# A transformer layer with windowed attention and a mixture of experts on 8 cores: shared-expert steps placed inside the attention's end, routing split in two, half the expert weights copied to bf16 in HBM

## The chip, the cores and the metric

The kernel runs on one Trainium2 chip, on 8 cores in two dies (cores 0 to 3 and 4 to 7). Every core works on its own 2048 tokens and none exchanges data with another. The metric is the device time in microseconds (us) of the slowest core. Engines are named as in the profile: PE (TensorE matmul; PEld its weight loads), DVE (VectorE), ACT (ScalarE), POOL (GpSimd) and SP (SyncE). POOL issues DMAs on the software queue q0, SP on the hardware queue q1.

## The reference

```
q  = ln(silu(x @ Wq) by head);  k = ln(silu(kv[:, :1024]) by head);  v = silu(kv)[:, 1024:]
wp = silu(x @ Wwin + bwin); width = sigmoid(wp[:16])*8 + 0.5; sharp = sigmoid(wp[16:])*9.5 + 0.5
attn = softmax(scores over 17 neighbours - (1 - sigmoid((width - rel)*sharp)) * 1e4)
x  = layernorm(x + silu((attn . v) @ Wout))
logits = x @ Wr + expert_bias;  top_v, top_i = top_k(logits, 2);  probs = softmax(top_v)
h_e = silu(x @ Wg[e]) * (x @ Wu[e]);  out = sum over the two experts of prob * (h_e @ Wd[e])
out = out + (silu(x @ Sg) * (x @ Su)) @ Sd
x  = layernorm(x + out)
```

E is 1024, with 16 heads of 64, 8 routed experts of width 512 and a shared expert (Sg, Su, Sd) of width 1024. Weights come as float32, matmuls run in bf16.

## The kernel before

Each engine has a program written out by hand, in order (one function per engine: sync, tensor, vector, scalar, gpsimd), and semaphores tie them together. An engine never overtakes its own order, so a waiting instruction holds up all behind it.

**Attention, 0 to about 602 us.** A loop of 27 steps s does 19 query tiles of 112 tokens in a software pipeline: the q, k and v projections while s is below 20, the scores of tile s-4, its softmax one step later (DVE, with a RECIPROCAL of `bden` at L1104), the attention's transposes (L711) and values (L725) one step after that, the output projection (`outproj`, L616), and `turn_of(s)`: one 128-token tile m whose first layer norm is done (`norm_x`, with its rstd from POOL at L1709 and L1710 and the bf16 high part `xhi` from POOL at L1658), which is transposed (`x_turn`, L744) and sent through the router (`router`, L753 to L758). Tiles 11, 12, 13, 14 and 15 have their turn at s = 21, 22, 23, 25 and 26. Scores, probabilities, k tables and norms go through HBM and back on q1 (`scdram`, `awdram`, `ktdram`, `x1dram`, `xbdram`), since the 17-wide band is read with shifted addresses. At s = 20 POOL issues the shared weights SG and SU (8 DMAs, 8 MB of float32, cast to bf16 on the way).

**Shared gate/up, about 602 to 777.** 32 steps k (token block tb = k // 8 of 512 tokens, feature block f = k % 8) of 8 gate matmuls (L824) and 8 up matmuls (L831) with 512 columns each. ACT takes silu of the gate (L1533), DVE multiplies by up into one of three `hsb` buffers (L1211), SP stores it to `hsdram` (L526, L527). Two PSUM pairs alternate with k.

**Routing.** Beside the shared steps. DVE picks the two experts of each token (`pick`, after logits of tile 15), PE counts ranks (`ranks`, after k = 4), DVE works out a slot (`places`, `slot_numbers`), POOL writes token and probability of each slot to `tabdram` by 32 indirect DMAs of 128 entries (L1772), and one DMA brings the table back as `tabi` (L1779), with 39 blocks of 128 slots.

**Expert tiles.** Weights come by POOL as float32 on q0 and are cast to bf16 in the buffer `wall`: gate and up of expert 0, Wd of 0, expert 1, then the scatters, then experts 2 to 7. `gather_rows(t)` (L1756) brings the 128 rows of tile t into one of three `xg` buffers, also on q0. For 39 tiles t, PE transposes xg (L866), runs 16 gate and up matmuls with 512 columns (L885) from the expert that `etab` names, and transposes the hidden rows (L920). Tile t below 8 also waits for all of expert t's weights. Gate/up done in wall is overwritten by Wd of experts 1 to 7, which POOL issues between its last gathers (L1750), each pair after `p_gu` of the 32nd and following tiles. Then 39 down tiles (L885, same line) scaled by the probability are stored to `ydram`.

**Tail.** 16 token tiles: the shared down matmuls (L968), two gathers of expert rows per tile, POOL adds (L1825), the last layer norm, output. The change leaves it as it is.

Of the kernel before, what the change touches and what calls it, by code (L numbers as in the profile page):

```python
# [19 lines left out]
TOK = 2048  # L20
# [22 lines left out]
DUMMY = TOK  # L43

# [37 lines left out]
def unit_krows(u):  # L82
    return [(j, 116) for j in range(4)] if u < 4 else [(0, 116), (1, 116), (2, 40)]

# [19 lines left out]
def build_program():  # L104
# [23 lines left out]
    rc_h = din("rc", [128, 126])  # L128
    ub_h = din("ub", [128, 256], BF16)
    ent_h = din("ent", [128, 64], I32)  # L130
    tab0_h = din("tab0", [128, 2 * ET], I32)
# [15 lines left out]
    tab_dram = nc.dram_tensor("tabdram", [128 * ET, 2], I32, kind="Internal").ap()  # L147
    y_dram = nc.dram_tensor("ydram", [128 * ET, E], F32, kind="Internal").ap()

    with contextlib.ExitStack() as st:  # L150
# [13 lines left out]
        def sem(name):  # L164
# [4 lines left out]
        onesrow = sb("onesrow", [1, 128], F32)  # L169
        biasrows = sb("biasrows", [1, 64], F32)  # L170
        wrf = sb("wrf", [128, 64], F32)
# [4 lines left out]
        rc = sb("rc_sb", [128, 126], F32)  # L176
# [7 lines left out]
        qr = [sb(f"qr{j}", [128, 8 * UT], BF16, sa) for j in range(2)]  # L184
        kr = [sb(f"kr{j}", [128, 8 * 464], BF16, sa) for j in range(2)]
# [46 lines left out]
        sf = contextlib.ExitStack()  # L232
        hx = sb("hx", [128, 6 * 512], BF16, sf)
        sil = [sb(f"sil{j}", [128, 512], F32, sf) for j in range(2)]
        hsb = [sb(f"hsb{j}", [128, 512], BF16, sf) for j in range(3)]
        xg = [sb(f"xg{j}", [128, 1024], BF16, sf) for j in range(3)]
        xgT = [sb(f"xgT{j}", [128, 1024], BF16, sf) for j in range(2)]
        tabi = sb("tabi", [128, 2 * ET], U32, sf)
        slots = sb("slots", [128, 32], U32, sf)
        etab = sb("etab", [1, 2 * ET], I32, sf)  # L240
        used1 = used[0]
        sr = contextlib.ExitStack()
        oh1 = sb("oh1", [128, 128], F32, sr)
        oh2 = sb("oh2", [128, 128], F32, sr)
        rt1 = sb("rt1", [128, 128], F32, sr)
        rt2 = sb("rt2", [128, 280], F32, sr)
        mk = sb("mk", [128, 128], BF16, sr)
        rs1 = sb("rs1", [128, 96], F32, sr)
        adr = sb("adr", [128, 32], U32, sr)
        adt = sb("adt", [128, 64], U32, sr)  # L250
        sr.close()
        used[0] = used1
        hb = [sb(f"hb{j}", [128, 512], BF16, sf) for j in range(2)]
        pad_to_end("padf", 139264, sf)
# [13 lines left out]
        pad_to_end("pado", 139264 - 65536, so)  # L268
        SD = sb("SD", [128, 8192], BF16, so)
        hs = sb("hs", [128, 8 * TOK], BF16, so)  # L270
        xs = [sb(f"xs{j}", [128, 1024], F32, so) for j in range(3)]
        yb = [sb(f"yb{j}", [128, 1024], F32, so) for j in range(3)]
        so.close()

        banks = [st.enter_context(nc.psum_tensor(f"ps{j}", [128, 512], F32))
                 for j in range(8)]
# [12 lines left out]
        m_wq = [sem(f"m_wq{j}") for j in range(4)]  # L289
        m_wk = [sem(f"m_wk{j}") for j in range(4)]  # L290
# [16 lines left out]
        m_sg = [sem(f"m_sg{j}") for j in range(4)]  # L307
        m_rc, m_tab0, m_sct, m_tab = (sem("m_rc"), sem("m_tab0"), sem("m_slotsc"),
                                      sem("m_tab"))
        m_hs = [sem(f"m_hs{j}") for j in range(3)]  # L310
        m_e = [sem(f"m_e{j}") for j in range(NEXP)]
        m_wd0 = sem("m_wd0")
# [80 lines left out]
        probs = tabi[:].bitcast(F32)  # L393
# [20 lines left out]
        def prog_sync(sp):  # L414
# [9 lines left out]
            sp.dma_start(out=bass.AP(tab_dram.tensor, 0, [[2 * ET, 128], [1, 2 * ET]]),  # L424
# [11 lines left out]
            def load_x(m):  # L436
                if m >= 3:
# [4 lines left out]
                             ).then_inc(m_xr[m % 3], 16)  # L442

# [6 lines left out]
            for s in range(NS):  # L450
# [60 lines left out]
                if nxt is not None:  # L511
                    if nxt >= 3:
                        sp.wait_ge(v_lo, nxt - 2)
                    load_x(nxt)
                if s % 4 == 3 and s < 20:
# [6 lines left out]
                                 ).then_inc(m_kt[u % 2], 16)  # L522
            attention_left(sp)
            for k in range(32):
                tb, f = k // 8, k % 8
                sp.wait_ge(v_shh, k + 1)  # L526
                sp.dma_start(out=bass.AP(hs_dram.tensor, TOK * f + 512 * tb,  # L527
                                         [[8 * TOK, 128], [1, 512]]),
                             in_=hsb[k % 3][:]).then_inc(m_hs[k % 3], 16)
# [1413 lines left out]
```

## Time and profile before

| | |
|---|---|
| median of 3 runs | 1234.99 us (1232.28 to 1244.34) |
| profiled execution | 1234.33 us, span of its slowest core (3) 1232.8 us |
| spans of cores 0 to 3 | 1217.2, 1231.0, 1219.8, 1232.8 us |
| spans of cores 4 to 7 | 1184.1, 1197.2, 1197.7, 1202.2 us |
| busy on core 3 | PE 71%, DVE 36%, ACT 27%, POOL 27% |
| DMA, core 3 | q1 101.93 MB, q0 71.39 MB |

Read it by stage, since each has a limit of its own: the share of PE over the whole span is an average of a busy attention, a sparse end of attention, and two stages after it that wait for DMAs.

### The profile page before, as it was taken

Reading aid. Unit: us, or ns where it says so; the run is one execution under the profiler, and the core shown is the slowest. Engines: PE = TensorE matmul, PEld = TensorE weight load, DVE = VectorE, ACT = ScalarE, POOL = GpSimd, SP = SyncE. Lnnn points to the kernel's source line nnn. Section 1 sums busy time; section 2 is a strip of 40 time slices with the busy share of each in tenths; the row PEclk is TensorE's granted clock in tenths of the full one; section 3 lists DMA queues with packets and bytes.
Section 4 is the critical chain, followed back from the end, with each engine's and each line's share of the span. In section 5 each row is a group of like instructions: output and inputs, shape, how many; then the busy total and the mean of one; then the engine's idle time right before and its main releaser. Section 6 shows DMA issues by size and latency. Waiting matters only on the chain.

```text
span 1232.8 us, 18920 instructions; the slowest of 8 cores (1184.1 to 1232.8 us)
## 1 busy us (share of the span) xinstructions
PE 871.7 (71%) x5704; PEld 458.1 (37%) x5704; DVE 444.0 (36%) x878; ACT 333.3 (27%) x600; POOL 327.0 (27%) x444
## 2 busy tenths in 40 slices
PE   4966878888887785445693569589996466896660
PEld 2533444545554553223341224245553232342220
DVE  2214645646654655263330011122332012323334
ACT  1232343443344334221210101012221022322333
POOL 3012123222322223121127200112222000027886
PEclk9987888979998887665796789889998797997885
DMA  9993445544654565942470981732226959876784
GB/s 165 167 180 77 95 99 123 131 101 110 143 113 107 114 156 121 170 112 91 104 134 8 181 160 36 127 92 66 65 65 120 166 120 318 313 289 218 260 272 172
DMA packets 122001, 174.52 MB, mean 142 GB/s; under 512 B 76108, under 2 KB 85836, under 8 KB 118324
## 3 DMA queue, kind: packets, MB, share of 16 engines
q1 hardware_dynamic: 101588, 101.93, 29.7%
q0 software_dynamic: 20320, 71.39, 29.4%
q8 instruction: 53, 0.87, 0.3%
q14 instruction: 40, 0.33, 0.1%
HBM read 152.18 MB, written 65.45 MB: 177 GB/s over the span
## 4 chain that ended last, share of the span: by engine, by line
PE 43%; DMA 20%; DVE 10%; issue 8%; POOL 8%; ACT 4%; another core or an unknown queue 4%; SPq 3%; DVEq 0%; ACTq 0%; POOLq 0%
PE ps L885 14%; PE ps L593 6%; DMA hsdram<-hsb 5%; DMA xg<-xbdram,tabi 5%; PE ps L604 5%; DMA ydram<-yb 4%; PE ps L616 4%; DVE bden L1104 3%; PE ps L831 2%; POOL XT L1825 2%; PE ps L824 2%; SPq L445 2%; POOL sil L1737 1%; PE ps L744 1%
## 5 line engine op out<-in xcount | busy, mean ns | idle before, releaser
L885 PE MATMUL ps<-wall,xgT 128*128 x624 | 147.8, 392 | 0.7 <-issue 0.7
L968 PE MATMUL ps<-SD,hs 128*128 128x512 bf16 x256 | 72.1, 448 | 37.3 <-DVE xs L1350 19.3
L831 PE MATMUL ps<-XT,SU 128*128 128x512 bf16 x256 | 68.3, 415 | 32.4 <-issue 18.2
L885 PEld LDWEIGHTS ps<-wall,xgT 128*128 128x128 bf16 x624 | 61.4, 101 | 70.4 <-issue 9.9
L593 PE MATMUL ps<-XT,WQ 128*128 128x448 bf16 (+1 forms) x320 | 73.3, 383 | 9.9 <-DVE wr L1026 9.9
L604 PE MATMUL ps<-WV,XT 128*128 128x512 bf16 x304 | 80.1, 413 | 0.0
L885 PE MATMUL ps<-wall,XT 128*128 x264 | 62.4, 395 | 22.9 <-DVE yb L1335 21.1
L593 PE MATMUL ps<-XT,WK 128*128 128x464 bf16 (+1 forms) x320 | 78.4, 398 | 0.0
L824 PE MATMUL ps<-XT,SG 128*128 128x512 bf16 x256 | 67.4, 411 | 15.3 <-ACT sil L1533 15.3
L711 PE MATMUL ps<-sb_ident,wide 112*128 112x112 bf16 (+1 forms) x304 | 25.8, 241 | 67.1 <-DVE att L1060 53.3
L1211 DVE TENSOR_TENSOR hsb<-sil,ps 128x512 bf16<-128x512 f32 x32 | 21.8, 688 | 142.5 <-DMA hsdram<-hsb 52.1
L1547 ACT ACTIVATE sil<-ps 128x512 f32<-128x512 f32 x39 | 23.3, 597 | 178.5 <-PE ps L885 178.5
L1322 DVE TENSOR_TENSOR hb<-sil,ps 128x512 bf16<-128x512 f32 x39 | 26.8, 688 | 121.5 <-ACT sil L1547 121.5
L1756 POOL DMA_INDIRECT xg<-xbdram,tabi x39 | 37.3, 957 | 120.0 <-PE ps L866 113.0
L616 PE MATMUL ps<-WO,XT 128*128 128x512 bf16 x256 | 64.4, 399 | 0.0
L1533 ACT ACTIVATE sil<-ps 128x512 f32<-128x512 f32 x32 | 19.0, 597 | 156.5 <-PE ps L824 68.3
L866 PE MATMUL ps<-sb_ident,xg 128*128 128x128 bf16 x312 | 25.4, 228 | 47.3 <-DMA xg<-xbdram,tabi 46.1
L968 PEld LDWEIGHTS ps<-SD,hs 128*128 128x128 bf16 x256 | 27.7, 111 | 81.5 <-issue 62.6
L1335 DVE TENSOR_SCALAR yb<-ps,tabi 128x512 f32<-128x512 f32 x39 | 29.3, 751 | 68.6 <-DMA ydram<-yb 43.7
L1443 ACT ACTIVATE kr<-ps 128x464 bf16<-128x464 f32 (+1 forms) x40 | 21.0, 526 | 118.9 <-PE ps L593 118.9
L831 PEld LDWEIGHTS ps<-XT,SU 128*128 128x128 bf16 x256 | 26.2, 104 | 70.0 <-issue 45.7
L1709 POOL TENSOR_SCALAR ust<-ust 128x1 f32<-128x1 f32 x16 | 4.4, 273 | 179.9 <-DVE ust L1138 179.9
(217 smaller groups left out, 1582.2 us busy)
## 6 DMA issues: line engine op xcount, KB each, us to landing
ydram<-yb SPq DMA_DIRECT2D x39, 512.0 KB, 4.1
scdram<-sw SPq DMA_DIRECT2D x36, 448.0 KB, 3.5
xr<-x SPq DMA_DIRECT2D x16, 512.0 KB, 6.7
x1dram<-xr SPq DMA_DIRECT2D x16, 512.0 KB, 6.1
wall<-Wg POOLq DMA_DIRECT2D x8, 1024.0 KB, 21.9
wall<-Wu POOLq DMA_DIRECT2D x8, 1024.0 KB, 26.9
wall<-Wd POOLq DMA_DIRECT2D x8, 1024.0 KB, 25.6
wide<-awdram SPq DMA_DIRECT2D x18, 448.0 KB, 5.1
```

What stands on the lines that cost most here:

```text
L593: ins = pe.matmul(pP[use % 2][:, 0:w], W[:, 1024 * c + 128 * k:1024 * c + 128 * k + 128], xt(k, col, w), start=k == 0, stop=k == 7)
L604: ins = pe.matmul(pP[use % 2][:], xt(k, TQ * i, 128), WV[:, 1024 * k + 512 * gi:1024 * k + 512 * gi + 512], start=k == 0, stop=k == 7)
L616: ins = pe.matmul(pP[use % 2][:], xt(k, 128 * m, 128), WO[:, 1024 * k + 512 * gi:1024 * k + 512 * gi + 512], start=k == 0, stop=k == 7)
L711: ins = pe.transpose(pTb[:, TQ * t:TQ * t + n], wide[i % 2][0:n, 128 * p:128 * p + 128], ident[0:n, 0:n])
L824: ins = pe.matmul(g[:], SG[:, 1024 * f + 128 * c: 1024 * f + 128 * c + 128], xt(c, 512 * tb, 512), start=c == 0, stop=c == 7)
L831: ins = pe.matmul(u[:], SU[:, 1024 * f + 128 * c: 1024 * f + 128 * c + 128], xt(c, 512 * tb, 512), start=c == 0, stop=c == 7)
L885: ins = pe.matmul(out, lhsT, w.bitcast(BF16), start=first, stop=last)
L968: ins = pe.matmul(b[z][:], hs[:, TOK * c + 128 * m: TOK * c + 128 * m + 128], SD[:, 1024 * c + 512 * z: 1024 * c + 512 * z + 512], start=c ...
L1104: chain(v.reciprocal(b3(bden, n), b3(bden, n)))
L1322: v.tensor_tensor(hb[t % 2][:], sil[t % 2][:], pairs[t % 2][1][:], ALU.mult).then_inc(v_h, 1)
L1335: v.tensor_scalar(yb[t % 3][:, 512:1024], pairs[(t + 2) % 3][1][:], probs[:, 2 * t + 1:2 * t + 2], None, ALU.mult).then_inc(v_y, 1)
L1756: q.indirect_dma_start(out=xg[t % 3][:], out_offset=None, in_=xb_dram, in_offset=bass.IndirectOffsetOnAxis(ap=tabi[:, 2 * t:2 * t + 1], ax ...
```

## The change

**24 shared steps in the attention.** The table FILL says for s = 21 to 26 how many shared steps stand at each of five places in the step, the same places in the programs of PE, ACT, DVE and SP. They use one PSUM pair (`pST`, `pA`), which the router and logits use too. `hsb` has six buffers. Eight steps are left for after the attention.

**Routing in two parts.** Part 0 has token tiles 0 to 11 (RB = 12): pick at the end of s = 23, ranks and addresses in s = 24, and 24 indirect DMAs from POOL at the end of its s = 24. Part 1 (four tiles, 8 indirect DMAs) follows the attention. An entry's place in `tabdram` is now 2048 times its expert plus its rank, so that part 0 needs no count of the later tokens. One indirect DMA then gathers the 39 blocks as 39 rows of 1 KB (`tb39`), two small float32 matmuls transpose them and DVE copies them to `toki` and `probs`.

**Weights by way of HBM.** In steps 5 to 19 POOL issues one DMA each (`precast`) from float32 to a bf16 copy, both in HBM: Wg and Wu of experts 4 to 7, Wd of 1 to 7, each 2 MB read and 1 MB written. Later SP brings these copies to `wall` on q1: experts 4 and 5 after the attention, 6 and 7 after the last shared step, Wd after `p_gu` 32 and on. On POOL remain experts 0 (now issued at s = 23), 1, 2, 3, and Wd of expert 0; no weight stands between the gathers any more. Tables GPOS and DPOS place the weights in `wall`.

Smaller: the router's and the window's bias is added by three bf16 matmuls in place of one in float32 (five DVE operations more at the start), and semaphores of WQ/WK and SG/SU are merged.

```diff
+RB = 12
+FILL = {21: (0, 0, 1, 1, 0), 22: (1, 1, 0, 1, 1), 23: (1, 1, 0, 1, 1),
+        24: (1, 1, 0, 1, 1), 25: (1, 1, 1, 1, 1), 26: (1, 1, 1, 1, 1)}
...
             def router(m):
...
                 pe.wait_ge(v_A, use)
+                if n_shared:
+                    pe.wait_ge(v_shh, n_shared)
...
+            def shared(k):
+                tb, f = k // 8, k % 8
+                g, u = pST, pA
+                if tb == 0 and f % 4 == 0:
+                    pe.wait_ge(m_sg[f // 4], 64)
+                if f == 0:
+                    pe.wait_ge(a_xt, 8 * tb + 7)
...
+                else:
+                    pe.wait_ge(a_shs, k)
...
+                if k:
+                    pe.wait_ge(v_shh, k)
+                pe.wait_ge(v_A, max(n_router, A_USE[("m", 39)] + 1))
...
-            for k in range(32):
+            for k in range(NFILL, 32):
                 shared(k)
-                if k == 4:
-                    ranks()
+                if k == NFILL + 1:
+                    ranks(1)
...
+                if s == 23:
+                    pick(0)
+                if s == 24:
+                    probabilities(0)
+                    addresses(0)
+                fill(s, 4)
             logits(NTT - 1)
+            pick(1)
...
+            def precast(n):
+                if n < 8:
+                    e, z = 4 + n // 2, n % 2
+                    src, dst = (Wg_h, Wu_h)[z][e], bass.AP(
+                        wgb_dram.tensor, (n // 2) * 128 * 8192 + 4096 * z,
+                        [[8192, 128], [1, 4096]])
+                else:
+                    src, dst = Wd_h[n - 7], wdb_dram[n - 8]
+                q.dma_start(out=dst, in_=src).then_inc(m_pre, 16)
...
             for s in range(NS):
                 i4 = at_tile(s, 4)
                 mt = turn_of(s)
+                if 5 <= s < 20:
+                    precast(s - 5)
                 if i4 is not None:
                     penalty_a(i4)
...
+                if s == 23:
+                    q.wait_ge(p_P, P_USE[("v", 2 * NAT - 1)] + 1)
+                    load_expert(0)
+                if s == 24:
+                    q.wait_ge(m_tab0, 16)
+                    scatters(0)
...
             attention_left(q)
-            load_expert(0)
-            load_down(0)
             load_expert(1)
-            q.wait_ge(v_ent, 1)
-            q.wait_ge(v_adr, 1)
...
+            load_expert(2)
+            scatters(1)
             q.wait_ge(m_sct, 16 * 32)
...
+            load_expert(3)
+            q.dma_start(out=wall[:, 0:4096], in_=Wd_h[0]).then_inc(m_wd0, 16)
+            q.wait_ge(v_route, 5)
             q.wait_ge(m_zero, 64)
-            for t in range(3):
+            for t in range(ET):
                 gather_rows(t)
```

Where the instructions stand now. POOL before, from the rstd and high part of tile 14 on (`ust` is the rstd, `xhi` the high part; two tiles, then weights and scatters):

```order
L1709 TENSOR_SCALAR ust<-ust 128x1
L1710 TENSOR_TENSOR ust<-ust,sb_gb 128x1
L1658 CAST xhi<-xr 128x1024
L1709 TENSOR_SCALAR ust<-ust 128x1
L1710 TENSOR_TENSOR ust<-ust,sb_gb 128x1
L1658 CAST xhi<-xr 128x1024
L1745 DMA wall<-Wg 128x4096
L1746 DMA wall<-Wu 128x4096
L1750 DMA wall<-Wd 128x4096
L1745 DMA wall<-Wg 128x4096
L1746 DMA wall<-Wu 128x4096
L1772 DMA tabdram<-ent_sb,adr 4992x2 x32
```

POOL in the changed kernel, from the weights of expert 0 on:

```order
L1933 DMA wall<-Wg 128x4096
L1934 DMA wall<-Wu 128x4096
L1943 DMA tabdram<-ent_sb,adr 16384x2 x24
L1917 TENSOR_SCALAR ust<-ust 128x1
L1918 TENSOR_TENSOR ust<-ust,sb_gb 128x1
L1866 CAST xhi<-xr 128x1024
L1917 TENSOR_SCALAR ust<-ust 128x1
L1918 TENSOR_TENSOR ust<-ust,sb_gb 128x1
L1866 CAST xhi<-xr 128x1024
```

Expert 0 and 24 of the 32 scatters have moved ahead of the rstd and high part of tiles 14 and 15.

PE before, s = 25 (tile 14): the transposes of the high part (`xhi`) follow directly on the values of s = 24 and its output projection (WO).

```order
L725 MATMUL ps<-att,vr 64x32 x16
L616 MATMUL ps<-WO,XT 128x512 x16
L744 MATMUL ps<-sb_ident,xhi 128x128 x8
L616 MATMUL ps<-WO,XT 128x512 x8
L744 MATMUL ps<-sb_ident,xlo 128x128 x8
```

PE in the changed kernel, the same stretch from the second output projection of s = 24 (SG is a shared step's gate, SU its up):

```order
L678 MATMUL ps<-WO,XT 128x512 x8
L851 MATMUL ps<-XT,SG 128x512 x8
L859 MATMUL ps<-XT,SU 128x512 x8
L851 MATMUL ps<-XT,SG 128x512 x8
L859 MATMUL ps<-XT,SU 128x512 x8
L851 MATMUL ps<-XT,SG 128x512 x8
L859 MATMUL ps<-XT,SU 128x512 x8
L851 MATMUL ps<-XT,SG 128x512 x8
L859 MATMUL ps<-XT,SU 128x512 x8
L809 MATMUL ps<-sb_ident,xhi 128x128 x8
L678 MATMUL ps<-WO,XT 128x512 x8
```

Four shared steps now stand ahead of the transposes of the high part.

SP in the changed kernel, from the last store of a high part on (`hsb` a shared step's result, `wgbdram` and `wdbdram` the bf16 copies):

```order
L549 DMA xbdram<-xhi 128x1024
L482 DMA hsdram<-hsb 128x512 x5
L574 DMA idf<-identf 39x39
L570 DMA wall<-wgbdram 128x8192 x2
L482 DMA hsdram<-hsb 128x512 x8
L570 DMA wall<-wgbdram 128x8192 x2
L590 DMA wall<-wdbdram 128x4096 x7
L610 DMA ydram<-yb 128x1024 x4
```

Before, this place of SP held only the 32 stores of `hsb`; the weights were all POOL's.

## Rows read from the trace of the kernel before

**Rows 1.** Spans and granted TensorE clock (1 is full speed)
```profile
core 3: 1232.8 us, clock 0.845
...
die 0 (median of its cores): 1225.4 us, clock 0.846
die 1 (median of its cores): 1197.4 us, clock 0.853
```

**Rows 2.** Stages, core 3: stretch, length, busy time (instructions), clock, DMA share, GB/s
```profile
465.00:602.00 137.00, 67.03 (x554) 39.14 (x551) 58.39 (x116) 40.48 (x67) 28.58 (x48) 0.67 0.52 115
602.00:777.00 175.00, 127.34 (x544) 53.68 (x543) 29.50 (x68) 19.11 (x33) 41.49 (x49) 0.82 0.54 107
777.00:997.00 220.00, 170.37 (x1093) 90.54 (x1091) 51.41 (x79) 41.45 (x77) 40.92 (x48) 0.89 0.47 97
997.00:1093.00 96.00, 72.75 (x314) 31.18 (x312) 28.54 (x38) 26.73 (x39) 0.00 (x0) 0.91 0.86 285
1093.00:1233.00 140.00, 72.36 (x259) 27.72 (x256) 50.08 (x113) 38.42 (x49) 100.84 (x113) 0.79 0.69 237
...
808.00:940.00 132.00, 132.00 (x881) 70.88 (x880) 40.64 (x63) 33.33 (x62) 31.49 (x35) 0.99 0.24 64
```

**Rows 3.** Groups by line, 602 to 778 us: count, busy, mean ns, idle before
```profile
L1772 POOL DMA_INDIRECT tabdram<-ent_sb,adr x32 | 30.8, 963 | 40.9 <-DVE adr L1281 32.5 <-issue 8.4
...
L1211 DVE TENSOR_TENSOR hsb<-sil,ps 128x512 bf16<-128x512 f32 x32 | 21.8, 688 | 142.5 <-DMA hsdram<-hsb 52.1 <-PE ps L831 46.4 <-remote 27.0
L1533 ACT ACTIVATE sil<-ps 128x512 f32<-128x512 f32 x32 | 19.0, 597 | 156.5 <-PE ps L824 68.3 <-remote 45.9 <-DVE hsb L1211 39.2
```

**Rows 4.** Chain that ended last, by time: start, length, what
```profile
324.13 1.86 DVE bden L1104
...
348.88 1.86 DVE bden L1104
...
387.19 5.58 DMA rkb<-ktdram
...
780.15 26.72 DMA xg<-xbdram,tabi
...
826.59 3.45 PE ps L885 x16
830.71 3.45 PE ps L885 x16
...
943.38 36.65 DMA xg<-xbdram,tabi
```

**Rows 5.** PE's waits, 465 to 603 us: total, times, longest
```profile
PE ps L711 <- DVE att L1060: 20.2, 5, 6.1
PE ps L744 <- POOL xhi L1658: 15.1, 3, 7.7
PE ps L711 <- DMA wide<-awdram: 13.7, 1, 13.7
```

**Rows 6.** DMA view, 602 to 640 us: busy share in 40 slices
```profile
DMA  0074999898989999999799999999999999873010
```

**Rows 7.** Timeline of POOL, a steady attention step: start, length, what, [idle before]
```profile
354.98 0.34 POOL L1709 TENSOR_SCALAR ust<-ust 128x1 f32<-128x1 f32 x1 [15.31 <-DVE ust L1138]
```

**Rows 8.** Timeline of DVE in the same step
```profile
345.44 0.17 DVE L1158 COPY lgall<-ps 128x8 f32<-128x8 f32 x1 [4.38 <-PE ps L758]
```

**Rows 9.** DMA view, 488 to 520 us: queues; issues with KB and landing time
```profile
q0 software_dynamic: 1145, 4.19, 85.4%
q1 hardware_dynamic: 1763, 1.83, 18.4%
...
rkb<-ktdram SPq DMA_DIRECT2D x1, 238.0 KB, 25.4
```

**Rows 10.** Timeline of PE on core 3, end of the last router
```profile
601.24 0.59 PE L758 MATMUL ps<-biasrows,onesrow 1*128 1x8 f32 x2
```

**Rows 11.** Timeline of PE on core 1, end of the last router
```profile
608.33 0.59 PE L758 MATMUL ps<-biasrows,onesrow 1*128 1x8 f32 x2
```

More of the change, by code:

```diff
@@ L83, in unit_krows, with fill_steps @@
     return [(j, 116) for j in range(4)] if u < 4 else [(0, 116), (1, 116), (2, 40)]
+def fill_steps(s, place):
+    first = sum(sum(v) for k, v in FILL.items() if k < s)
+    row = FILL.get(s, (0,) * 5)
+    first += sum(row[:place])
+    return range(first, first + row[place])
+NFILL = sum(sum(v) for v in FILL.values())
+GPOS = [4, 5, 0, 1, 2, 3, 6, 7]
+DPOS = [0, 73728, 81920, 90112, 98304, 8192, 16384, 24576]
 P_USE, A_USE = {}, {}
@@ L514, in prog_sync @@
                     load_x(nxt)
+                for place in range(5):
+                    for k in fill_steps(s, place):
+                        store_hidden(k)
                 if s % 4 == 3 and s < 20:
@@ new lines, in fill, with ranks @@
+            def fill(s, place):
+                for k in fill_steps(s, place):
+                    shared(k)
+            def ranks(b):
+                c0, c1 = (0, 8 * RB) if b == 0 else (8 * RB, 128)
+                pe.wait_ge(v_mk, b + 1)
+                if b == 0:
+                    pe.wait_ge(m_rc, 48)
+                    pe.wait_ge(a_S, 2 * NAT)
+                else:
+                    pe.wait_ge(v_adr, 1)
+                U, ones = ub[:, 0:128], ub[:, 128:256]
+                pe.matmul(pS[0][:, c0:c1], U, mk[:, c0:c1], start=True, stop=False)
+                last = c1 // 8 - 1
+                for d in range(1, last + 1):
+                    lo = max(c0, 8 * d)
+                    ins = pe.matmul(pS[0][:, lo:c1], ones, mk[:, lo - 8 * d:c1 - 8 * d],
+                                    start=False, stop=d == last)
+                if b:
+                    for m in range(NTT):
+                        ins = pe.matmul(pS[1][:, 0:8], ones, mk[:, 8 * m:8 * m + 8],
+                                        start=m == 0, stop=m == NTT - 1)
+                ins.then_inc(p_rank, 1)
@@ L1160, in logits, with shared_hidden, fill @@
                                 pA[:, 0:8], ALU.add).then_inc(v_A, 1)
+            def shared_hidden(k):
+                v.wait_ge(a_shs, k + 1)
+                v.wait_ge(p_shu, k + 1)
+                if k >= 6:
+                    v.wait_ge(m_hs[k % 6], 16 * (k // 6))
+                v.tensor_tensor(hsb[k % 6][:], sil[k % 2][:], pA[:],
+                                ALU.mult).then_inc(v_shh, 1)
+            def fill(s, place):
+                for k in fill_steps(s, place):
+                    shared_hidden(k)
@@ new lines, in prog_vector @@
+                fill(s, 4)
+            logits(NTT - 1)
+            pick(1)
+            attention_left(v)
+            for k in range(NFILL, 32):
+                shared_hidden(k)
+                if k == NFILL + 1:
+                    probabilities(1)
+                    addresses(1)
+                if k == NFILL + 2:
+                    tiles_of_experts()
+                if k == NFILL + 3:
+                    experts_of_tiles()
+                if k == NFILL + 4:
+                    slot_numbers()
```

569 lines of the change are left out of this document (327 added, 242 removed).

## The prediction

> **What bounds the kernel now.** I read the spans first, then the stages, then in each stage what is waited for. The slowest core is core 3 of die 0, and die 0 is 28 us longer than die 1 [rows 1]. The stages of core 3 [rows 2] show that no one engine bounds the whole. From 465 to 602 us, the attention's end, PE is busy 67.0 of 137 us at a clock of 0.67. From 602 to 777, shared gate/up, it is busy 127.3 of 175. From 777 to 997, expert gate/up, 170.4 of 220. The two last stages, 96 us of down tiles at 285 GB/s and 140 us of tail with POOL busy for 100.8, are left as they are by the change.
>
> What PE waits for differs by stage. In the attention's end it waits for DVE's copies (20.2 us), for POOL's high parts (15.1) and for one late DMA (13.7) [rows 5]. In the shared stage 32 steps of 16 matmuls would take 32 x 3.45 = 110 us at full clock, since 16 matmuls of 512 columns take 3.45 [rows 4]; they took 175. The stage waits for the stores of `hsb` (52.1 us) and for something of another core (45.9 on ACT) [rows 3]; the latter lies where POOL issues its 32 scatters. In the expert stage tiles follow each other at 830.71 - 826.59 = 4.12 us [rows 4], PE busy without a gap from 808 to 940 [rows 2], so 39 tiles need 161 us; the rest are two gathers that landed 26.72 and 36.65 us late on the chain [rows 4]. They stand in q0's order behind 8 MB of expert weights and behind the Wd loads.
>
> **The attention's end.** 24 steps add 24 x 3.45 = 82.8 us to PE there. Bounds: nothing, if they all go into PE's idle 137 - 67 = 70 us, with a higher clock for the rest; or 82.8 plus 24 scatters, if nothing overlaps. A scatter costs 963 ns and a gap of 8.4 / 31 = 0.27, so 1.23 us [rows 3], and 24 take 29.5. I take values between, by the waits [rows 5]. The late DMA's 13.7 us lies at s = 21 and 22, where four steps fit: -13.7. Of the 20.2 + 15.1 = 35.3 us of waits for DVE and POOL some four fifths hold a step, since each is 4 to 7 us long and has steps ahead of it: -28. DVE's order delays the rest. The scatters stand on POOL ahead of the rstd and `xhi` of tile 14, and PE's transposes of tile 14 wait for those. Of 29.5 us the four shared steps ahead of these transposes hide 13.8; 15.7 are exposed: +15.7. Sum: 82.8 - 13.7 - 28 + 15.7 = +56.8. The last router ends at 601.8 on core 3 [rows 10], and then at 658.6.
>
> **From the last router to the first expert tile.** What has to arrive is experts 1, 2, 3 and Wd of 0 as float32, 14 MB on q0, and four bf16 copies, 8 MB on q1. Five loads of 2 MB kept the DMA engines busy for 35 slices of 0.95 us, 33 us, so 6.7 us per 2 MB [rows 6]; seven take 47. The copies have no row of their own: at the 285 GB/s of the down stage [rows 2] 8.4 MB take 29 us; if what counts is the bf16 written, as for the casting loads (1 MB in 6.7 us), 53. I take 29, since a copy is a plain read like the traffic of that stage. Together 76. The eight shared steps that are left (28 us), routing part 1, eight scatters (10 us), the block gather and the two transposes run beside these loads. If the loads were gone, this chain would show instead: about 28 us of steps, 10 of scatters and some 10 of table, 48 in all. The gathers of tokens stand behind 14 MB in q0, so the first tile can start after 47 / 0.85 (q0's share against q1 [rows 9]) = 55 us plus some 8 for the pause while the scatters land, 63; tiles 4 to 7 need copies that come at 76. Between 63 and 77 I take 72: 730.6. Before it was 780, with the second wait behind it.
>
> **Expert tiles.** Wd of experts 1 to 7 now comes on q1 and no weight stands between the gathers, so both late gathers go. 39 x 4.12 + 4 to start + 2 to the down tiles = 167: 897.6 in place of 997, -99.4. The down tiles and the tail keep 96 and 140 us.
>
> **Copies in the attention.** 15 precasts read 2 MB and write 1 MB each. The nearest row is 6.7 us per casting load, 15 x 6.7 = 100 us in all. If hidden, they cost nothing. What hides them: POOL issues each at a step's start, when the band of this step's softmax has come and POOL is idle for 15.31 us [rows 7]; the step's next transfers on q1 come later, and DVE waits 4.38 us for PE in this stretch [rows 8]. At the three unit boundaries (every fourth step) k tables go out and back in just this stretch (5.58 us for one [rows 4]); there I charge 1.7 us each, so +5. If the cover is gone, a precast costs up to 6.7.
>
> The rows show what such a collision costs. While SG and SU came, q0 had 85.4% of the engines and q1 18.4%, and the k table took 25.4 us to land in place of 5.58 [rows 4, 9]: q1 nearly stood still. The trace agrees on the standstill, and shows nothing on transfers that start before or after.
>
> The bias costs the same in three bf16 matmuls as in one of 0.59 us within a third of a microsecond per tile, and the five DVE operations at the start lie beside the first loads: nothing.
>
> **Sum.** 1232.8 - 99.4 + 5 = 1138.4 for core 3. Its last router ended 7.1 us before core 1's [rows 10, 11]; I add that in full, since the loads start from there: 1145.5. With the 1.5 us around the span that the profiled execution shows (1234.33 against 1232.8), 1147. That execution is 0.7 us under the median of 3 runs, which changes nothing.
>
> **Rivals.**
> - Copies exposed: slower than before. Each precast holds q1 up for 6.7 us inside the loop scores, HBM, softmax, HBM, values, which bounds a step. 1147 - 5 + 100 = 1242. It decides from (1235 - 1142) / 15 = 6.2 us a precast. For it speaks the standstill of [rows 9]; against it the 15.31 and 4.38 us of slack and that SG and SU were four times 2 MB in a row.
> - Half exposed, or the scatters' stall on die 0 recurring: the waits for another core took up to 45.9 us for 32 scatters [rows 3], die 1 finished 28 us earlier. 24 scatters now stand inside the attention; 24/32 of 28 us is 21 more: 1168. For it speaks that the scatters are the same DMAs; against it that the table is spread wider.
> - Loads after the attention later: copies at 53 us and none beside the tiles, 47 + 53 = 100 in place of 72: 1175.
> - Attention's end better filled: +25 in place of +57, if the waits take the steps in full and the clock rises from 0.67: 1115. Against it, DVE and ACT run in order with the steps between.
> - The steps go in but the expert stage doesn't shrink, since the gathers wait elsewhere: 1147 + 54 = 1201. Against it, no weight is left ahead of them in q0's order.
>
> **How the numbers follow.** Forecast, 1130 to 1160: 0.45. Stall or half exposed: 0.15. Later loads: 0.12. Better filled: 0.14. Expert stage unchanged: 0.05. Copies exposed: 0.09, of which 0.02 stays within 1% of 1235. The range 1102 to 1205 leaves out the exposed copies and the far ends of the others, nearly 2 in 10. 1% is about what a measurement of this kernel can tell from no change: faster 0.86, same 0.05, slower 0.09.
>
> **What would show it.** Right: softmax reciprocals (L1104 before) still 348.88 - 324.13 = 24.75 us apart in steady attention steps [rows 4]; the last router at 650 to 665; the first expert tile some 72 us later; no wait of PE for `xg` over 5 us; down tiles and tail of 96 and 140. Wrong: steps of 28 us or more in the attention (copies); PE waiting for `xhi` of tile 14 by 30 us or more (scatters); gate/up waiting for `wall` copies (q1).

## The result and the profile after

The changed kernel takes 1199.47 us (median of 4 runs, 1196.64 to 1220.52) against 1234.88 for the kernel before, a ratio of 0.970 [0.963, 0.976]. The gain is 35 us where 88 were forecast. The direction held and the time lies in the stated range, but the gain is less than half of its forecast. The same kernel on another chip (e14 below) has 1211.73 us and a ratio of 0.980 [0.974, 0.987], so the gain is 2 to 3%.

Spans and granted clock of the profiled execution, changed kernel:

```profile
core 3: 1186.1 us, clock 0.858
...
die 0 (median of its cores): 1181.7 us, clock 0.864
die 1 (median of its cores): 1196.6 us, clock 0.854
```

In this execution die 1 ran longer at a lower clock, so the rows below are those of core 3 of die 0, the core of [rows 1 to 10], and the ratios compare only executions without such a disturbance.

Stages of core 3, columns as in [rows 2] (the busy times are those of PE, PEld, DVE, ACT and POOL): from the softmax of step 20 to the last router, to the first expert matmul, expert tiles, down tiles, tail.

```profile
485.00:685.00 200.00, 145.50 (x922) 69.68 (x920) 75.16 (x156) 48.66 (x81) 50.71 (x66) 0.84 0.49 105
685.00:784.00 99.00, 33.92 (x182) 15.81 (x182) 17.77 (x66) 4.99 (x9) 16.93 (x20) 0.68 0.96 178
784.00:951.00 167.00, 163.32 (x1076) 87.10 (x1075) 49.73 (x77) 41.48 (x77) 33.65 (x36) 0.99 0.36 102
951.00:1046.00 95.00, 74.85 (x314) 32.01 (x315) 28.54 (x38) 26.79 (x39) 0.00 (x0) 0.89 0.86 288
1046.00:1186.00 140.00, 69.39 (x256) 26.93 (x254) 48.13 (x113) 38.35 (x49) 100.48 (x113) 0.80 0.69 237
```

The three last rows are close to the forecast of 167, 96 and 140 us; in the expert tiles PE is nearly full at a granted clock of 0.99. The second row is not: in 99 us PE works for 34, and the DMA engines are busy for 0.96 of it while they move 178 GB/s; in the down stage 0.86 moves 288.

Three moments cut the rest. Timelines of the changed kernel, DVE at step 20 and PE at the last router and the first expert tile:

```profile
484.74 1.85 DVE L1218 RECIPROCAL bden<-bden 112x272 f32<-112x272 f32 x1
```

```profile
684.80 0.23 PE L829 MATMUL ps<-bias,onesb 1*128 1x8 bf16 x3
...
780.82 1.01 PE L968 MATMUL ps<-sb_ident,xg 128*128 128x128 bf16 x8 [20.14 <-DMA xg<-xbdram,toki]
783.87 5.95 PE L987 MATMUL ps<-wall,xgT 128*128 x16
```

DVE's step 20 in the kernel before:

```profile
471.95 1.85 DVE L1104 RECIPROCAL bden<-bden 112x272 f32<-112x272 f32 x1
```

So against the forecast for core 3: softmax of step 20 at 484.7 instead of 472.0 + 5 (8 us late); from there to the last router 200.3 instead of 129.9 + 56.8 (14); to the first expert matmul 98.8 instead of 72 (27); from there to the end 402 instead of 403. That is the 48 us between 1138.4 and 1186.1.

PE's waits, changed kernel, 485 to 686 us (total, times, longest):

```profile
PE ps L859 <- issue: 16.4, 1, 16.4
PE ps L851 <- DMA SU<-Su: 13.3, 1, 13.3
PE ps L776 <- DVE att L1174: 11.8, 4, 4.1
...
PE ps L851 <- issue: 5.6, 1, 5.6
```

Against [rows 5], the late `wide` is gone, but the shared weights SU now cost the same 13 us; the waits for DVE's copies went from 20.2 to 11.8, and the wait for `xhi` is no longer among the long ones on this core. New are 22 us of "issue", in which PE stood in the middle of a shared step and waited for nothing that the profile shows.

PE's waits, 686 to 952 us, and POOL's, 485 to 800 us:

```profile
PE ps L957 <- DVE tf L1420: 35.6, 1, 35.6
PE ps L968 <- DMA xg<-xbdram,toki: 21.9, 3, 20.1
```

```profile
POOL ust L1917 <- DVE ust L1252: 65.1, 5, 23.4
POOL tb L2004 <- DMA tabdram<-ent_sb,adr: 46.1, 1, 46.1
```

POOL stood 46.1 us until its scatters had landed (32.2 on core 0, where the first tile came only 2 us sooner after the router). The wait begins with the rest of experts 1 and 2, which stand ahead of the scatters in q0. Expert 3, Wd of expert 0 and all gathers are queued behind that wait, and PE waits for the routing table (35.6) and then for the first tokens (20.1).

DMA view of the changed kernel, 690 to 784 us in 40 slices of 2.35 us:

```profile
DMA  9999999999999967788899999799999999999960
GB/s 356 234 248 223 244 209 289 244 230 160 179 174 201 75 22 31 47 90 112 185 108 29 61 82 126 156 272 376 327 279 261 251 192 167 171 178 216 225 274 0
```

Until 720 us the loads come in at 160 to 356 GB/s. In slices 14 to 24, from 720 to 746 us, the DMA engines are 6 to 9 tenths busy and move 77 GB/s on average. Under way then are the 8 KB of scatter entries on q0 and bf16 weights on q1; POOL goes on at 751.8, some 31 us after the strip began.

The kernel before had its 32 scatters where no weights were under way. Timeline of its POOL, the first instruction behind them:

```profile
679.58 0.57 POOL L1779 DMA_DIRECT2D tabi<-tabdram  x1 [1.72 <-DMA tabdram<-ent_sb,adr]
```

There POOL waited 1.7 us for them to land. The same small writes land as fast as they are issued there, and slowly among loads here.

### The profile page after: what moved, and what is told of

Same layout as the page of the kernel before. It is cut to its first block, busy times and chain, and to the rows that moved or that the text cites. A ratio compares the mean times of both kernels' runs of the same rounds, so it can differ in the third digit from the quotient of the medians.

```text
span 1197.2 us, 19167 instructions; the slowest of 8 cores (1176.0 to 1197.2 us)
## 1 busy us (share of the span) xinstructions
PE 854.2 (71%) x5755; PEld 449.1 (38%) x5755; DVE 448.4 (37%) x924; ACT 332.9 (28%) x601; POOL 323.5 (27%) x444
## 4 chain that ended last, share of the span: by engine, by line
PE 41%; DMA 24%; DVE 10%; issue 9%; POOL 8%; ACT 4%; SPq 2%; another core or an unknown queue 1%; DVEq 1%; ACTq 0%; POOLq 0%
PE ps L987 14%; PE ps L655 4%; PE ps L666 4%; DMA ydram<-yb 4%; DMA tabdram<-ent_sb,adr 4%; PE ps L678 3%; PE ps L859 3%; PE ps L851 3%; DMA xg<-xbdram,toki 3%; DMA scdram<-sw 3%; DMA awdram<-prb 3%; DVE bden L1218 2%; DMA rkb<-ktdram 2%; POOL XT L2039 2%; DMA WK<-Wk 2%
## 5 line engine op out<-in xcount | busy, mean ns | idle before, releaser
L987 PE MATMUL ps<-wall,xgT 128*128 x624 | 144.7, 386 | 0.3
L1073 PE MATMUL ps<-SD,hs 128*128 128x512 bf16 x256 | 68.7, 432 | 39.2 <-DVE xs L1537 21.4
L655 PE MATMUL ps<-XT,WQ 128*128 128x448 bf16 (+1 forms) x320 | 70.7, 373 | 16.4 <-DMA WK<-Wk 16.4
L655 PE MATMUL ps<-XT,WK 128*128 128x464 bf16 (+1 forms) x320 | 81.3, 409 | 0.0
L987 PE MATMUL ps<-wall,XT 128*128 x264 | 64.1, 404 | 20.1 <-DVE yb L1522 18.3
L1992 POOL DMA_INDIRECT xg<-xbdram,toki x39 | 37.0, 948 | 139.7 <-PE ps L968 126.2
L859 PE MATMUL ps<-XT,SU 128*128 128x512 bf16 x256 | 64.9, 399 | 9.9 <-DVE hsb L1281 6.4
L678 PE MATMUL ps<-WO,XT 128*128 128x512 bf16 x256 | 60.2, 379 | 0.0
L1522 DVE TENSOR_SCALAR yb<-ps,probs 128x512 f32<-128x512 f32 x39 | 29.3, 751 | 67.1 <-DMA ydram<-yb 39.7
L1198 DVE TENSOR_TENSOR band<-band,rkb 112x272 f32<-112x272 f32 (+1 forms) x19 | 16.7, 880 | 95.5 <-DMA rkb<-ktdram 53.0
L851 PEld LDWEIGHTS ps<-XT,SG 128*128 128x128 bf16 x256 | 25.3, 103 | 66.6 <-issue 42.7
```

The costliest lines, as they stand in the source:

```text
L655: ins = pe.matmul(pP[use % 2][:, 0:w], W[:, 1024 * c + 128 * k:1024 * c + 128 * k + 128], xt(k, col, w), start=k == 0, stop=k == 7)
L678: ins = pe.matmul(pP[use % 2][:], xt(k, 128 * m, 128), WO[:, 1024 * k + 512 * gi:1024 * k + 512 * gi + 512], start=k == 0, stop=k == 7)
L851: ins = pe.matmul(g[:], SG[:, 1024 * f + 128 * c: 1024 * f + 128 * c + 128], xt(c, 512 * tb, 512), start=c == 0, stop=c == 7)
L859: ins = pe.matmul(u[:], SU[:, 1024 * f + 128 * c: 1024 * f + 128 * c + 128], xt(c, 512 * tb, 512), start=c == 0, stop=c == 7)
L987: ins = pe.matmul(out, lhsT, w.bitcast(BF16), start=first, stop=last)
L1073: ins = pe.matmul(b[z][:], hs[:, TOK * c + 128 * m: TOK * c + 128 * m + 128], SD[:, 1024 * c + 512 * z: 1024 * c + 512 * z + 512], start=c ...
```

## The experiments

The moments of every run, means over the eight cores from their timelines: s20 is the start of the RECIPROCAL of step 20, A the end of the last router, G the first expert matmul; "tiles" runs from G to the end of the last gate/up matmul. The ratio is to the kernel before on the same chip; one without an interval rests on one or two executions of the kernel, and for e5 to e8 on one of the kernel before (1236.41 us). e8 and e9 leave tokens out of the table and e10 leaves the table as it was at the start, so their times are not those of complete kernels.

| run | s20 | A - s20 | G - A | tiles | us | ratio |
|---|---|---|---|---|---|---|
| before | 474.1 | 130.6 | 157.9 | 211.3 | 1234.88 | 1 |
| changed | 489.1 | 197.5 | 99.2 | 165.8 | 1199.47 | 0.970 [0.963, 0.976] |
| e14, changed again | 494.1 | 197.5 | 103.2 | 166.6 | 1211.73 | 0.980 [0.974, 0.987] |
| e4, no steps moved | 496.2 | 154.1 | 154.0 | 162.4 | 1216.95 | 0.972 [0.960, 0.983] |
| e8, without 24 scatters | 493.1 | 175.0 | 105.1 | 165.6 | 1184.97 | 0.958 |
| e9, without 8 scatters | 497.5 | 199.3 | 67.2 | 169.3 | 1185.68 | 0.954 |
| e1, ranks permuted | 493.8 | 198.7 | 96.8 | 166.3 | 1202.64 | 0.961 [0.953, 0.969] |
| e10, entries 512 B apart | 495.5 | 196.8 | 84.6 | 161.0 | 1186.46 | 0.955 |
| e12, entries 64 B apart | 498.5 | 194.7 | 83.9 | 164.6 | 1192.53 | 0.967 [0.958, 0.975] |
| e13, e12 and table first | 499.9 | 197.2 | 86.4 | 167.0 | 1200.07 | 0.968 [0.961, 0.976] |
| e5, copies 6, 7 held | 494.5 | 199.7 | 103.3 | 166.3 | 1215.60 | 0.983 |
| e6, table first | 500.6 | 196.7 | 102.4 | 166.6 | 1213.88 | 0.982 |
| e2, scatters at s = 26 | 493.6 | 178.6 | 149.1 | 166.4 | 1243.92 | 0.995 [0.989, 1.001] |
| e7, scatters in three runs | 495.2 | 198.3 | 116.9 | 166.0 | 1232.63 | 0.997 |
| e3, no bf16 copies | 476.4 | 201.2 | 81.0 | 237.7 | 1240.99 | 1.000 [0.992, 1.007] |
| e11, seven more copies | 497.2 | 250.0 | 79.3 | 165.2 | 1243.65 | 1.000 [0.996, 1.004] |

### What the eight late scatters cost (e9)

```diff
-            scatters(1)
-            q.wait_ge(m_sct, 16 * 32)
+            q.wait_ge(m_sct, 16 * 24)
```

> The changed kernel without the 8 scatters of part 1, which leaves the tokens of tiles 12 to 15 out of the table. Theory (the 8 scatters hold the DMA engines up for some 25 us between experts 1, 2 and expert 3): the first expert tile starts 70 to 80 us behind the last router in place of 97 to 101. Rival (the bytes of the loads set it): 92 us or more.

G - A is 67.2 us, where the kernels that have these scatters at this place, 8 B apart, show 97 to 103 on other chips. PE's waits on core 0, 694 to 800 us:

```profile
PE ps L968 <- DMA xg<-xbdram,toki: 20.6, 2, 20.3
PE ps L957 <- DVE tf L1420: 6.9, 1, 6.9
```

The wait for the table is nearly gone; what is left is the tokens behind the float32 weights. So eight scatters that POOL issues in 10 us cost 30 to 36.

### Whether it is the entries' spacing (e1, e10, e12, e13, e14)

e1 permutes the ranks within each block of 128 slots, so that neighbours in rank lie apart by 37 entries, still 8 B each within one KB. e10 writes to another tensor at 512 B per entry. e12 is a whole kernel with the entries 64 B apart; the table then comes back as rows of 8 KB.

```diff
+                chain(spread(adr[:, m0:m0 + nm], rs1[:, 80:80 + nm], nm))      # e1
...
-    tab_dram = nc.dram_tensor("tabdram", [NEXP * TOK, 2], I32, kind="Internal").ap()
+    tab_dram = nc.dram_tensor("tabdram", [8 * NEXP * TOK, 2], I32, kind="Internal").ap()
+        tb39 = xgall[:].bitcast(I32)
+                v.tensor_scalar(adr[:, m0:m0 + nm], rs1[:, 80:80 + nm], 8.0, None,
+                                ALU.mult)
```

> The changed kernel with the entries of one block permuted: an entry's place within its block of 128 is 37 times its rank modulo 128, in the table and in the slot numbers alike, so that consecutive ranks lie 296 bytes apart and not 8. Same number of DMAs, same loads. In the changed kernel PE is nearly idle for about 30 us while the 24 scatters of part 0 run, and the 8 scatters of part 1 land 44 us after the last is issued. Theory layout (8-byte writes next to each other in one line hold each other up): PE's idle time beside part 0 falls under 12 us, part 1 lands within 20 us, and the time falls to 1150 to 1175. Rival run (a run of indirect DMAs stops the other engines' signals whatever the addresses): both stay within 5 us and the time at 1192 to 1204.

> The changed kernel whose scatters write into another tensor with entries 512 bytes apart in place of 8, while the table that is gathered keeps its start values, which here are valid tokens in a fixed mix; so routing has no part in what is computed, and everything else runs as before. Theory (8-byte writes close together in HBM are slow): from the softmax of step 20 to the last router 185 us or less in place of 192 to 203, and the first expert tile 85 us or less behind it in place of 97 to 101. Rival (the small writes are slow wherever they go): 190 to 205 and 95 to 105.

> The changed kernel with entries of the table 64 bytes apart in place of 8 (1 MB in HBM, set up in step 4 by one DMA; the table's blocks are rows of 8 KB), everything else as it was, and the whole computed. Theory (small writes close together hold the DMA engines up, and 64 bytes are far enough): the first expert tile starts 83 to 90 us behind the last router in place of 96 to 101, time 10 to 16 us under the changed kernel on the same chip. Rival (the distance has to be some hundred bytes more): 95 to 102 us and no gain.

> The changed kernel itself, for comparison on the same chip: from the softmax of step 20 to the last router 191 to 203 us, the first expert tile 96 to 102 us behind it, 0.965 to 0.975 of the kernel before.

e1 changed nothing (96.8). e10 and e12 brought G - A to 85 and 84. In none of them did the attention's end get clearly shorter (198.7, 196.8 and 194.7 us), where e10's expectation had 185 or less, so the spacing is not what the 24 scatters cost there. e14 and e12 ran on the same chip; PE's wait for the table on core 0 and the DMA view, e14 (692 to 797 us) and then e12 (697 to 780):

```profile
PE ps L957 <- DVE tf L1420: 41.3, 1, 41.3
...
GB/s 90 312 287 240 206 206 259 262 256 183 189 167 192 171 156 191 74 24 47 31 46 59 36 87 93 132 181 243 305 293 253 197 187 187 172 184 164 209 145 3
```

```profile
PE ps L959 <- DVE tf L1423: 20.7, 1, 20.7
...
GB/s 0 113 332 257 221 257 201 221 265 280 245 225 126 129 178 184 156 183 172 177 189 191 155 332 253 300 320 304 249 320 284 296 213 221 213 217 209 310 140 16
```

The same wait in e10, core 3:

```profile
PE ps L958 <- DVE tf L1422: 20.6, 1, 20.6
```

With 8 B between entries the strip has nine slices in a row under 100 GB/s; with 64 B only the first and the last slice are. PE's wait falls by 21 us on this core (from 38.3 to 23.9 and from 41.8 to 23.6 on cores 3 and 5), and G - A by 19. POOL's own wait is no such measure: on core 0 it falls from 49.3 to 29.6, on core 3 only from 34.4 to 31.3. Eight times the distance gives all that 64 times gives, and a permutation within the same KB gives nothing. This points to how many entries share a short stretch of HBM; the mechanism behind it is not shown. e12 is also the best complete kernel: 1192.53 beside 1211.73 for the changed one on this chip, its slowest execution (1205.57) under the other's fastest (1206.68). Some 17 us remain between e10 and e9, which ran on one chip; PE's wait for the table, 21.2 us on core 0 of e10 against 6.9 in e9, has most of them, and what else it waits for is open.

e14 has the stages of the changed kernel; its first tile (103.2) and its ratio (0.980) lie just above what was expected.

The Trainium skill, "DMA: Bandwidth & Descriptors", section "Specifications", names 512 B as the smallest transfer at line rate, with a read-modify-write below it. All these entries have 8 B, so by the size alone the three spacings would cost the same; the runs show 103, 84 and 85 us, and the runs decide.

### Whether it is the place in the queue (e5, e6, e13)

e5 holds the copies of experts 6 and 7 on SP until the scatters have landed. e6 moves expert 2 behind the gather of the table; e13 does the same to e12.

```diff
+            sp.wait_ge(m_sct, 16 * 32)      # e5, ahead of experts 6 and 7
...
-            load_expert(2)                  # e6 and e13, ahead of scatters(1)
+            load_expert(2)                  # behind the table's gather
```

> The changed kernel with one wait more on SP: the bf16 copies of experts 6 and 7 are issued only when all scatters have landed. In the changed kernel the 8 scatters of part 1 land 25 us after the loads ahead of them, while the DMA engines are busy and move under 100 GB/s. Theory (the copies and the scatters hold each other up): the landing shrinks by 15 us or more, the first expert tile starts 80 to 88 us behind the last router in place of 99, time 1180 to 1190 where the changed kernel would have 1200. Rival (the scatters are slow by themselves and hold up whatever runs beside them): the landing stays slow, the copies come later, and the first tile starts 97 to 108 us behind the router, time 1197 to 1212.

> The changed kernel with expert 2 moved on POOL from ahead of the 8 scatters of part 1 to behind the gather of the table, so that 4 MB and not 8 stand ahead of the scatters in the queue. Theory (what counts behind the attention is the scatters' place behind the loads): they land some 13 us earlier, and the first expert tile starts 85 to 92 us behind the last router. Rival (total bytes and the scatters' own time count, wherever they stand): 96 to 105 us.

> The kernel with entries 64 bytes apart, and expert 2 moved on POOL from ahead of the 8 scatters of part 1 to behind the gather of the table. Theory (with the writes fast, what is left is the table's place behind 8 MB of loads): the first tile starts 5 to 12 us earlier than with the distance alone. Rival (bytes in all set it): within 4 us of it.

None moved the first tile: G - A is 103.3, 102.4, and 86.4 beside 83.9. In e5 POOL still waits 45.6 us on core 3. In e6 and e13 the table itself did come earlier. Its gather on POOL, core 0, e13 and then e12:

```profile
730.26 0.95 POOL L2006 DMA_INDIRECT xgall<-tabdram,row  x1 [13.30 <-DMA tabdram<-ent_sb,adr]
```

```profile
747.55 0.95 POOL L2007 DMA_INDIRECT xgall<-tabdram,row  x1 [29.62 <-DMA tabdram<-ent_sb,adr]
```

17 us earlier for the table gave nothing to the first tile, since the tokens then wait behind the same weights, moved to the other side of the table. So the scatters cost the DMA engines' time, wherever they stand among the loads, and not POOL's wait as such. The pair e6 and e13 also parts the spacing from the loads: with 4 MB ahead in both, POOL's wait on core 3 is 31.7 us at 8 B and 11.9 at 64 B. The collision with the copies of experts 6 and 7 is not the cause either; no run held back those of 4 and 5.

### The 24 scatters in the attention (e8, e2, e7)

```diff
-                    scatters(0)             # e8: none at s = 24
...
-                if s == 24:                 # e2
+                if s == 26:
...
-                if s == 24:                 # e7
+                if s >= 24:
-                    scatters(0)
+                    scatters(0, range(4 * (s - 24), 4 * (s - 24) + 4))
```

> The changed kernel without the 24 scatters of part 0, which leaves the tokens of tiles 0 to 11 out of the table (their entries keep the dummy token). Theory (scatters cost the attention's end 25 to 30 us, half by order and half by the stop of the engines): from the softmax of step 20 to the last router 170 to 178 us in place of 200. If only the order counts (15.7 us): 183 to 187. If the shared steps alone stretch it: 195 or more.

> The changed kernel with the 24 scatters of part 0 moved on POOL from the end of step 24 to the end of step 26, behind the high part of tile 15. Theory (the scatters cost the attention's end some 30 us, by order and by the stop of the other engines): the last router ends 25 to 35 us earlier, at 655 to 665, and the 30 us come back behind it since experts 1 and 2 are issued behind the scatters: time 1185 to 1205. Rival (the shared steps and not the scatters stretch the attention's end): the last router moves by under 10 us and the time grows by 20 or more.

> The changed kernel with the 24 scatters of part 0 in three runs of 8, at the end of POOL's steps 24, 25 and 26. Theory (the wait of tile 14's high part behind 29.5 us of scatters and the stop of the engines in a long run cost some 28 us in all): with runs of 9.8 us, which four or five shared steps cover, the last router ends 15 to 28 us earlier, time 1175 to 1192 on a chip where the changed kernel has 1200. Rival (each scatter costs its time wherever it stands, since the engines stop beside any of them): the last router moves by under 8 us and the time stays within 6 us.

e8: A - s20 fell from 197.5 to 175.0, so the scatters cost 22.5 us. PE's waits of e8 on core 3, 491 to 665 us, hold no "issue" any more; the two longest:

```profile
PE ps L851 <- DMA SU<-Su: 15.7, 1, 15.7
PE ps L776 <- DVE att L1174: 11.4, 4, 3.7
```

On core 0 of the changed kernel it is the order on POOL that was forecast, with a 16.3 us wait of PE for `xhi` (timeline):

```profile
647.15 0.81 DVE L1259 TENSOR_SCALAR xr<-xr,ust 128x1024 f32<-128x1024 f32 x1 [16.44 <-POOL ust L1918]
649.62 1.01 PE L809 MATMUL ps<-sb_ident,xhi 128*128 128x128 bf16 x8 [16.32 <-POOL xhi L1866]
```

On core 4, as on core 3 above, PE, DVE and ACT stand still together for 18 to 26 us, for something that the profile puts on no engine of the core:

```profile
650.94 0.69 DVE L1281 TENSOR_TENSOR hsb<-sil,ps 128x512 bf16<-128x512 f32 x1 [20.70 <-remote]
651.88 1.86 PE L859 MATMUL ps<-XT,SU 128*128 128x512 bf16 x4 [18.47 <-issue]
657.99 0.60 ACT L1684 ACTIVATE sil<-ps 128x512 f32<-128x512 f32 x1 [26.14 <-remote]
```

The two replace each other more than they add up, since POOL goes on with its scatters while the others stand. The changed kernel's A - s20 is 191.4 us on core 0 and 202.8 on core 6. e12 parts them by die: waits of PE on core 3 and of ACT on core 4, 560 to 700 us:

```profile
PE ps L811 <- POOL xhi L1869: 15.7, 1, 15.7
```

```profile
ACT sil L1687 <- remote: 22.3, 1, 22.3
```

Cores 0 to 3, with the order's wait alone, need 193.2 us on average, cores 4 to 7, with the stop, 196.3. Against 175.0 in e8 the order costs 18 and the stop 3 more there. e1, e10 and e13 show the same split by die, whatever the spacing, with 5 to 10 us more on cores 4 to 7.

e2 puts the scatters behind the last high part: A - s20 fell by 19 us, but G - A rose by 50, and the time missed the expected 1185 to 1205. PE's waits on core 0, 600 to 830 us:

```profile
PE ps L957 <- DVE tf L1420: 44.3, 1, 44.3
PE ps L859 <- DVE hsb L1281: 32.3, 3, 30.9
```

All 32 scatters now land beside the weights, and the steps stop there, since the stores of `hsb` land late (DVE waits 41.0 us for them). e7 gained nothing in A - s20, against its theory, and lost 14 us behind it beside e5 and e6 on its chip. The place at s = 24 is the cheapest of the three.

### What the moved steps are worth (e4)

```diff
-FILL = {21: (0, 0, 1, 1, 0), 22: (1, 1, 0, 1, 1), 23: (1, 1, 0, 1, 1),
-        24: (1, 1, 0, 1, 1), 25: (1, 1, 1, 1, 1), 26: (1, 1, 1, 1, 1)}
+FILL = {}
```

> The changed kernel with an empty table of places: all 32 shared steps run behind the attention, routing still in two parts. Theory (behind the attention the loads set the end, so steps there cost little beyond the time that they take themselves, and the 24 steps in the attention bring only what lies in PE's idle time): the last router ends at 620 to 645, the first expert tile starts 115 to 130 us behind it, time 1175 to 1200, so within 2% of the changed kernel. Rival (the steps in the attention are the main gain): time 1215 or more.

Without the 24 steps A - s20 is 43 us shorter and G - A 55 longer; the time is 1216.95 beside 1202.64 for e1 on the same chip. Expected were 115 to 130 us from the router to the first tile and a time of 1175 to 1200; so the steps are worth more than that theory had it. Moving 83 us of PE work gained some 12 to 14, since with the steps moved the loads and the scatters set the first tile. e4 also shows the order on POOL bare: PE waits up to 31.8 us for `xhi` on core 0, and 16.3 where the steps stand ahead.

### The copies in HBM (e3, e11)

e3 has no precasts: POOL loads experts 4 to 7 and Wd as float32 among the gathers. e11 goes the other way, with seven more precasts at s = 24, so that experts 1 to 3 and Wd of 0 come on q1 too.

```diff
-                if 5 <= s < 20:             # e3
-                    precast(s - 5)
...
+                    for n in range(15, 22): # e11, behind scatters(0)
+                        precast(n)
```

> The changed kernel without the copies by way of HBM: no precast in the attention, and experts 4 to 7 and Wd of 1 to 7 come as float32 on the software queue as before the change (experts 4 to 7 behind the first three gathers, Wd between the last gathers). Theory (the precasts slow the attention by 13 to 25 us): the softmax of step 20 comes at 468 to 474 us as before the change, in place of 485 to 493; behind the attention the gathers wait for loads again, and the time is 1205 to 1235. Rival (the precasts are hidden, the steps got longer for another reason, as the three bias matmuls or merged semaphores): the softmax of step 20 stays at 485 or later.

> The changed kernel with 7 more precasts (Wg and Wu of experts 1 to 3, Wd of 0), issued by POOL behind the 24 scatters, where the DMA engines are nearly idle, and their copies on the hardware queue between the stores of the shared steps in place of 14 MB of float32 loads behind the attention. Theory (behind the attention the loads and the scatters queued behind them set the end): the scatters of part 1 have no loads ahead of them, 14 MB at 6.7 us per 2 MB become 7 MB of copies at about 3.7 us per MB, and the first expert tile starts 70 to 85 us behind the last router; with up to 5 us more in the attention's end the time falls by 10 to 25 us against the changed kernel, to 0.945 to 0.96 of the kernel before. Rival (scatters beside copies cost what they save): 95 to 105 us and no gain.

e3: the softmax of step 20 starts at 476.4, against 494 in e1 and e2, with copies, on this chip: 15 precasts cost 18 us. In exchange the tiles take 238 us in place of 166, and PE's waits on core 3, 674 to 1000 us, show why:

```profile
PE ps L953 <- DMA xg<-xbdram,toki: 86.8, 5, 39.3
```

So in this order of loads nothing of the gain is left without the copies: the time is that of the kernel before. In e11 the first tile comes 20 us sooner after the router and the router 52 us later. On core 0, PE's waits (600 to 760 us) and the precasts' landing (632 to 747 us):

```profile
PE ps L867 <- DVE hsb L1289: 32.3, 3, 24.1
PE ps L817 <- POOL xhi L1874: 20.0, 1, 20.0
```

```profile
wgbdram<-Wg POOLq DMA_DIRECT2D x3, 1024.0 KB, 44.1
```

Shared over the seven, a precast costs 7.5 us here: DVE waits 53.0 us for the stores of `hsb`, which run beside the precasts, and PE waits for DVE. e11 gained nothing, where 10 to 25 us were expected.

## Why the prediction missed

**From the last router to the first expert tile: the step that failed.** It let eight scatters of 10 us run "beside these loads", gave them a pause of 8 us to land, and took 72 us. It measured 99. e9 shows the loads' part well sized: without the scatters 67 us, inside the 63 to 77. The term that failed is the landing of the scatters: 1024 entries of 8 B among loads cost 30 to 36 us (e9), and the strip on core 3 lasts 31, where 8 were put. The 8 had no row behind it, and the issue times of [rows 3] were taken where no weights ran beside the scatters. e12 shows that 19 us of it come from the entries' closeness. The place of each DMA in q0's order was not what mattered (e6, e13).

**The attention's end.** 24 steps, without scatters, cost 175.0 - 130.6 = 44.4 us; the prediction had 82.8 - 13.7 - 28 = 41.1. That sum came out, though not each of its parts: the 13.7 us of `wide` turned into 13.3 for SU. The scatters cost 22.5 (e8) where 15.7 were put, inside the bounds up to 29.5. The order on POOL gives some 18 of it, and PE's wait for `xhi`, 16.3 us, is about what was worked out. The stop of engines was a rival, with 21 us more on die 0; it came on cores of both dies, and adds 3 to 11 us to the order's wait. The last router of core 3 came at 685 and not at 650 to 665.

**Precasts.** 5 us were put for 15; core 3 lost 12.8, and e3 gives 18 on its chip. The mechanism is the one named, another transfer held up, but the cover was counted too large: a precast lands in 12.4 us beside the attention's transfers, where 6.7 (one load of five in a row) was the price, and it meets the stores of the scores, which the sum left out. DMA view of the changed kernel, 320 to 400 us, core 3, and then the kernel before:

```profile
scdram<-sw SPq DMA_DIRECT2D x6, 448.0 KB, 10.2
...
wdbdram<-Wd POOLq DMA_DIRECT2D x2, 1024.0 KB, 12.4
```

```profile
scdram<-sw SPq DMA_DIRECT2D x8, 448.0 KB, 3.4
```

With the rule of turns that was cited from the Trainium skill ("DMA: Bandwidth & Descriptors", "Queues, rings and completion order") the store agrees: it lands 6.8 us later. Most of it falls in slack all the same: 12.8 / 15 = 0.85 us reach the softmax, and the rival of 1242 needed 6.2. In e11, at the attention's end, it is 7.5.

**Expert tiles, down tiles, tail.** 167, 96 and 140 were forecast and 167, 95 and 140 measured. With no weight between them the late gathers of [rows 4] are gone; one wait of 20.1 us for `xg` is left, ahead of the first tile, where none over 5 was expected.

**The slowest core.** 7.1 us were added for it. In the profiled execution the slowest core ended 11.1 us after core 3, in four others 7 to 16: some 4 us of the miss.

**The rivals.** "Later loads" put 100 us to the first tile, and 99 were measured. But it was built on copies that take 53 us, and e9 shows that weights and copies fit into 67; it had the size and not the cause. "Expert stage unchanged" gave 1201, next to the 1199 measured, by chance: that stage did shrink to 167. "Copies exposed" holds in e11 alone.

## What to carry to other kernels

Cost a scatter by when its data land among what else is under way, not by the time to issue it. Where many small entries go to HBM beside large loads, leave room between them: 64 B in place of 8 B took 19 us off the critical path here. Before work is moved into another stage, ask what sets the end of the stage that it leaves: 24 steps moved were worth 12 to 14 us, since loads and scatters set it.

## What was not expected of the hardware

- DMA engines 6 to 9 tenths busy moved 22 to 185 GB/s, 77 on average, while 8 KB of entries, 8 B apart, landed among weights. At 64 B there is no such strip, and without weights beside them 32 scatters had landed 1.7 us after the last was issued.
- During 24 indirect DMAs issued by POOL, PE, DVE and ACT stop on most cores: on cores 3 to 7 of the changed kernel PE for 8 to 19 us, in the middle of a group of matmuls, and DVE and ACT for up to 27 and 29. It goes with the scatters (e8). In e1, e10, e12 and e13 cores 4 to 7 stop and cores 0 to 3 don't, at 8, 64 and 512 B alike; in the changed kernel cores of both dies do. It adds only 3 to 11 us here, since POOL's order makes the others wait anyway; what stops the engines is open.
- A DMA from float32 to bf16 within HBM lands in 12.4 us, and a small store of q1 beside it in 10.2 in place of 3.4.
